# Last layers of a graph network: engine orders from a list scheduler, norm scales and biases folded into weights, sums on GpSimd

### What does this kernel compute?

```python
x = x + _L2_ffn_ref(_layernorm(x), ...)    # layer F: top 2 of 8 experts, 128 -> 341 -> 128
#   h = silu(x @ w1[e]) * (x @ w3[e]);  y = h @ w2[e];  out = sum of gates * y
x = x + _L3_gnn_ref(_layernorm(x), ...)    # layer G: dense graph convolution
#   A_hat = A + eye;  dis = (rowsum(A_hat) + EPS) ** -0.5
#   out = relu((dis * A_hat * dis) @ (H @ W.T + b) * mask)
x = x + _L3_ffn_ref(_layernorm(x), ...)    # layer H: top 2 of 8 experts, 128 -> 256 -> 128
#   xn = _layernorm(x) * gamma + beta;  logits = xn @ Wr + br
#   h = gelu(xn @ W1[e] + b1[e]);  y = h @ W2[e] + b2[e];  out = sum of w * y
```

### What does the change do?

- `Timetable` gives way to `Plan`: each phase is a task with an engine, a duration, what it waits for, a rank, and for some a PSUM bank that it takes or gives back. `solve` schedules them greedily, and each engine follows the order of the start times.
- `xF` and `xH` are paced: 16 expert tiles of F (18 pairs of H) are ranked into a stretch of 100 us beside the middle work of the other half, and the rest beside the dispatch that follows it. Norms between the layers run over pieces of 16 tiles, not 32.
- Biases and the affine norm go into weights: the first feature column of the normed rows is replaced by ones (by `dis` in G), `W[0]` is subtracted from the other rows, and row 0 holds the bias. gamma and beta of H are multiplied in (`FoldedAffine`, 5 small steps). The up bias and the one-row matmuls of H are gone; VectorE adds the down bias and multiplies by the gate instead of ScalarE (`finish`). H's up projection has two PSUM banks, not one.
- GpSimd adds the two expert results, the identity to the adjacency (one matmul of two in G is gone) and G's residual.
- Half of the tiles are normalised on ScalarE, half on VectorE.

```diff
-class Timetable:
-
...
-    def follow(self, programs):
-
-        for _, _, name, p, item in sorted(self.entries):
-            phase = programs[name].get(p) if name in programs else None
-            if phase is not None:
-                phase(item)
-
-
...
+class FoldedAffine:
+
+
...
+        for q in range(self.PARTS + 1):
+            w, row = ((self.part(self.w_up, q), self.part(self.first_row, q)) if q < self.PARTS
+                      else (logits.gate[:, :], logits.gate_b[:, :]))
+            self.bank.wait_written(dve, ("fold", q))
+            link(dve.tensor_scalar(w, w, gamma, None, ALU.mult))
+            yield
+            link(dve.scalar_tensor_tensor(w, row, self.minus[:, 0:1], w, ALU.mult, ALU.add))
+            dve.tensor_tensor(w[0:1, :], row[0:1, :], self.bank.bank[0:1, 0:w.shape[1]], ALU.add).then_inc(self.bank.read, 1)
+            self.bank.wait_read(dve, ("fold", q))
+            dve.sem_inc(self.ready, 1)
+            yield
...
 class GeluRun(ExpertRun):
...
@@ -2561,11 +2647,11 @@
 
         def up(p):
             pe.wait_ge(self.xT_ready, p + 1)
-            if p >= 1:
-                pe.wait_ge(self.h_ready, p)
+            if p >= 2:
+                pe.wait_ge(self.act_ready, p - 1)
...
@@ -2583,19 +2669,16 @@
         def down(p):
             pe.wait_ge(self.hT_ready, p + 1)
             if p >= 1:
-                pe.wait_ge(self.y_ready, p)
+                pe.wait_ge(self.down_read, p)
             for i in range(2):
                 e = experts.of(2 * p + i, 1)
                 for c, (f0, nf) in enumerate(m.chunks):
-                    nc.tensor.matmul(self.pY[:, i * D:(i + 1) * D], self.hT[p % 2][:, i, c, :],
-                                     self.w_down[:, bass.ds(e, 1), c, :].rearrange("p o d -> p (o d)"),
-                                     start=(c == 0), stop=False)
-                last = nc.tensor.matmul(self.pY[:, i * D:(i + 1) * D], self.ones[0:1, :],
-                                        self.b_down[0:1, bass.ds(e, 1), :].rearrange("p o f -> p (o f)"),
-                                        start=False, stop=True)
+                    last = nc.tensor.matmul(self.pY[:, i * D:(i + 1) * D], self.hT[p % 2][:, i, c, :],
+                                            self.w_down[:, bass.ds(e, 1), c, :].rearrange("p o d -> p (o d)"),
...
-            act.wait_ge(self.h_ready, p + 1)
+            act.wait_ge(self.up_done, p + 1)
             if p >= 2:
                 act.wait_ge(self.h_turned, p - 1)
-            nc.scalar.activation(self.act_h[p % 2], self.h[p % 2], ACT.Gelu).then_inc(self.act_ready, 1)
+            nc.scalar.activation(self.act_h[p % 2], self.pUp[p % 2][:, :].rearrange("p (i f) -> p i f", i=2),
+                                 ACT.Gelu).then_inc(self.act_ready, 1)
 
         def turn_h(p):
...
     def dve(self, dve):
-        m = self.m
         experts = TileExperts(dve, self.TILE_E, self.route.routed)
 
-        def activate(p):
+        def tails(p):
             if p == 0:
                 dve.wait_ge(self.loaded, self.n_loads)
             self.tails(dve, p)
-            dve.wait_ge(self.up_done, p + 1)
-            if p >= 2:
-                dve.wait_ge(self.act_ready, p - 1)
+
+        def finish(p):
+            u = p % self.SLOTS
+            self.slot_free(dve, p)
+            dve.wait_ge(self.down_done, p + 1)
             for i in range(2):
-                e = experts.of(2 * p + i, 0)
-                last = dve.tensor_tensor(self.h[p % 2][:, i, :], self.pUp[:, i * m.hidden:(i + 1) * m.hidden],
-                                         self.b_up[:, bass.ds(e, 1), :].rearrange("p o f -> p (o f)"), ALU.add)
-            last.then_inc(self.h_ready, 1)
-
-        return phases(None, None, None, None, activate)
+                e = experts.of(2 * p + i, 1)
+                last = dve.tensor_tensor(self.yc[p % 2][:, i, :], self.pY[:, i * D:(i + 1) * D],
+                                         self.b_down[:, bass.ds(e, 1), :].rearrange("p o f -> p (o f)"), ALU.add)
+            last.then_inc(self.down_read, 1)
+            dve.wait_ge(self.down_read, p + 1)
+            for i in range(2):
+                last = dve.tensor_scalar(self.y[u][:, i, :], self.yc[p % 2][:, i, :], self.weight[u][:, i:i + 1], None,
+                                         ALU.mult)
...
+    def pool(self, pool, h):
+        def add_both(g):
+            u = g % self.PARTS
+            pool.wait_ge(self.part_in[u], 32 * (g // self.PARTS + 1))
+            first, second = (self.part[u][:, k, :, :] for k in range(2))
+            pool.tensor_tensor(first, first, second, ALU.add).then_inc(self.both_ready, 1)
+
+        return phases(None, add_both)
+
     def dve(self, dve, h):
-        def add_first(g):
+        def add(g):
             u = g % self.PARTS
-            dve.wait_ge(self.part_in[u], 32 * (g // self.PARTS + 1))
-            dve.tensor_tensor(group(self.X, g), group(self.X, g), self.part[u][:, 0, :, :], ALU.add).then_inc(self.half_done, 1)
-
-        def add_second(g):
-            u = g % self.PARTS
...
+                pool.wait_ge(self.zeroed, 2)
+            pool.wait_ge(self.adjT_in[u], 32 * (g // 2 + 1))
+            adjT = self.adjT[u][:, :, :]
+            pool.tensor_tensor(adjT, adjT, bcast(self.ident[:, :].unsqueeze(1), [P, GT, P]), ALU.add).then_inc(self.self_added, 1)
+
+        def add(g):
+            pool.wait_ge(self.rectified, 2 * g + 2)
+            pool.tensor_tensor(group(self.X, g), self.dh[g % 2][:, :, :], group(self.X, g), ALU.add).then_inc(self.x_done, 1)
+
...
+            self.pL.wait_read(pe, ("G", g))
+            pe.wait_ge(self.self_added, g + 1)
             if g >= 1:
                 pe.wait_ge(self.rectified, 2 * g)
             for j in range(GT):
-                nc.tensor.matmul(self.pA[:, j * D:(j + 1) * D], self.adjT[g % 2][:, j, :], self.dh[g % 2][:, j, :],
-                                 start=True, stop=False)
-                last = nc.tensor.matmul(self.pA[:, j * D:(j + 1) * D], self.ident[:, :], self.dh[g % 2][:, j, :],
-                                        start=False, stop=True)
+                last = nc.tensor.matmul(self.pA[:, j * D:(j + 1) * D], self.adjT[g % 2][:, j, :], self.dh[g % 2][:, j, :],
+                                        start=True, stop=True)
             last.then_inc(self.agg_done, 1)
 
...
+                t = g * GT + j
+                last = dve.tensor_scalar(lnb[:, j, 1:D], X[:, t, 1:D], self.MEAN[:, t:t + 1], self.R[:, t:t + 1],
+                                         ALU.subtract, ALU.mult)
+            last.then_inc(self.first_ready, 1)
+
+        def evict(g):
+            self.pL.wait_written(dve, ("G", g))
+            if g >= 2:
+                dve.wait_ge(self.x_done, g - 1)
+            dve.tensor_copy(self.dh[g % 2][:, :, :], self.pL.bank[:, :].rearrange("p (t d) -> p t d", t=GT)
...
+    def solve(self):
+
+        waiting = {k: len(set(t["after"])) for k, t in self.tasks.items()}
+        users = {}
+        for k, t in self.tasks.items():
+            for d in set(t["after"]):
+                users.setdefault(d, []).append(k)
+        ready = {k: t["at"] for k, t in self.tasks.items()}
+        open_tasks = {}
+        for k, t in self.tasks.items():
+            if not waiting[k]:
+                open_tasks.setdefault(t["engine"], []).append(k)
+        free, self.start, held = {}, {}, {}
+        while True:
+            best = None
+            for engine, keys in open_tasks.items():
+                for k in keys:
+                    bank, turn = self.tasks[k]["takes"], self.tasks[k]["turn"]
+                    if (bank is not None and held.get(bank)) or (turn is not None and turn not in self.start):
+                        continue
+                    at = max(ready[k], free.get(engine, 0.0), self.free_banks.get(bank, 0.0))
+                    now = max(at, free.get(engine, 0.0))
+                    if best is None or (now, self.tasks[k]["rank"]) < best[0:2]:
+                        best = (now, self.tasks[k]["rank"], k)
+            if best is None:
+                break
+            now, _, k = best
+            t = self.tasks[k]
+            self.start[k] = now
+            free[t["engine"]] = now + t["lasts"]
+            open_tasks[t["engine"]].remove(k)
+            if t["takes"] is not None:
+                held[t["takes"]] = True
+            if t["gives"] is not None:
+                held[t["gives"]] = False
+                self.free_banks[t["gives"]] = now + t["lasts"] + HOP
+            for u in users.get(k, ()):
+                waiting[u] -= 1
+                hop = HOP if self.tasks[u]["engine"] != t["engine"] else 0.0
+                ready[u] = max(ready[u], now + t["seen"] + hop)
+                if not waiting[u]:
+                    open_tasks.setdefault(self.tasks[u]["engine"], []).append(u)
+        assert len(self.start) == len(self.tasks)
+        return self
+
+    def follow(self, programs):
+
```

(130 more changed lines are left out.)

596 lines of the change are left out of this document (353 added, 243 removed).

### Where does the old version spend its time?

One profiled execution on the slowest core, in us unless ns is written; L12 is line 12 of the kernel. 1 busy time (PEld: TensorE's weight loads), 2 busy tenths in 40 slices (PEclk: granted clock), 3 DMA queues, 4 the chain that ended last, 5 costly groups with the idle time before them and its releaser, 6 DMA issues. The chain is left out here.

```text
span 2402.4 us, 41069 instructions
## 1 busy us (share of the span) xinstructions
PE 1732.0 (72%) x10904; PEld 1379.3 (57%) x10904; DVE 1252.4 (52%) x3737; ACT 941.9 (39%) x2446; POOL 1000.0 (42%) x1019
## 2 busy tenths in 40 slices
PE   3999960089926994999465518999994088881994
PEld 2777660067725883999243516777873077760773
DVE  5999834168967674555587422225462045610322
ACT  2444431123305431444363105666663055430551
POOL 3999703724417000111010276774236622276442
PEclk9999955589967996999686558999997579875996
DMA  9940023211125101000001214224111221121524
GB/s 210 283 105 2 2 61 97 78 44 49 53 73 177 28 21 79 2 2 2 2 1 34 65 52 130 80 79 125 48 45 44 84 81 44 40 65 61 160 69 118
DMA packets 234025, 167.80 MB, mean 70 GB/s; under 512 B 45949, under 2 KB 218682, under 8 KB 232407
## 3 DMA queue, kind: packets, MB, share of 16 engines
q1 hardware_dynamic: 210423, 115.47, 19.3%
q0 software_dynamic: 23392, 49.71, 6.2%
HBM read 91.44 MB, written 78.59 MB: 71 GB/s over the span
## 5 line engine op out<-in xcount | busy, mean ns | idle before, releaser
L2662 POOL DMA_INDIRECT dram_H_result<-Z_y,Z_place x144 | 143.7, 998 | 237.1 <-ACT Z_y L2629 211.8
L2519 POOL DMA_INDIRECT dram_F_result<-Z_y,Z_place x144 | 142.8, 992 | 163.6 <-ACT Z_y L2490 144.3
L2507 DVE TENSOR_TENSOR Z_act_h<-Z_h,psum 128x341 f32<-128x341 f32 x144 | 73.6, 511 | 197.6 <-PE psum L2435 171.7
L2289 POOL DMA_INDIRECT dram_F_rows<-Z_XM,Z_F_rows x128 | 125.4, 980 | 97.9 <-DVE Z_F_rows L2248 59.2
L786 POOL TENSOR_TENSOR all_X<-all_X,all_L_ffn_bo 128x128 f32<-128x128 f32 x64 | 29.1, 455 | 324.1 <-DVE D_lnb L120 324.1
L2648 DVE TENSOR_TENSOR Z_h<-psum,Hw_b_up 128x256 f32<-128x256 f32 x144 | 54.8, 420 | 182.6 <-PE psum L2568 180.3
L2289 POOL DMA_INDIRECT dram_H_rows<-Z_XM,Z_H_rows x128 | 124.1, 969 | 39.0 <-issue 38.4
L116 DVE BATCH_NORM_STATS2 all_STATS<-all_X 128x6 f32<-128x128 f32 x512 | 120.4, 284 | 36.4 <-DVE all_X L409 10.3
L1805 POOL DMA_INDIRECT dram_B_result<-B_y,B_place x80 | 78.9, 986 | 131.2 <-DVE B_y L1792 89.7
L2558 PE MATMUL psum<-all_ident,Z_xt 128*128 128x128 f32 x144 | 32.2, 309 | 133.3 <-DMA Z_xt<-dram_H_rows 133.3
L351 POOL TENSOR_TENSOR A_k_wide<-A_qk,A_head_of 128x1024 f32<-128x1024 f32 x64 | 121.5, 1898 | 7.8 <-ACT A_qk L309 2.8
(11 more groups left out here) (419 smaller groups left out, 5067.5 us busy)
## 6 DMA issues: line engine op xcount, KB each, us to landing
dram_F_rows<-all_blank SPq DMA_DIRECT2D x1, 9504.0 KB, 56.3
dram_H_rows<-all_blank SPq DMA_DIRECT2D x1, 9504.0 KB, 78.0
Z_xt<-dram_F_rows SPq DMA_DIRECT2D x72, 132.0 KB
Z_xt<-dram_H_rows SPq DMA_DIRECT2D x72, 132.0 KB, 2.3
D_w<-in_L_ffn_Wr POOLq DMA_DIRECT2D x8, 1024.0 KB, 5.3
Z_part<-dram_F_result SPq DMA_DIRECT2D x32, 256.0 KB, 3.6
Z_part<-dram_H_result SPq DMA_DIRECT2D x32, 256.0 KB, 3.8
dram_B_rows<-all_blank SPq DMA_DIRECT2D x1, 5200.0 KB, 31.4
```

Source lines behind the costliest of these rows:

```text
L2289: pool.indirect_dma_start(self.rows.rearrange("n c -> (n c)").unsqueeze(1), bass.IndirectOffsetOnAxis(ap=self.ROWS[:, t, k:k + 1], axis=0) ...
L2507: dve.tensor_tensor(self.act_h[t % 2], self.h[t % 2], self.pGate[:, 0:m.hidden], ALU.mult).then_inc(self.act_ready, 1)
L2519: pool.indirect_dma_start(self.result, bass.IndirectOffsetOnAxis(ap=self.place[v][:, t % 2:t % 2 + 1], axis=0), self.y[u][:, t % 2, :], No ...
L2662: pool.indirect_dma_start(self.result, bass.IndirectOffsetOnAxis(ap=self.place[v][:, i:i + 1], axis=0), self.y[u][:, i, :], None, bounds_c ...
```

### How long did it take before?

| what | value |
|---|---|
| profiled execution | 2404.18 us, span 2402.4 us |
| PE busy | 1732.0 us (72%) |
| DVE busy | 1252.4 us (52%) |
| ACT busy | 941.9 us (39%) |
| POOL busy | 1000.0 us (42%) |
| start of layer F's logits | 1310 us |
| PE's granted clock, whole span | 0.83 of full speed |

### What did the forecast say?

The bound was to alternate between TensorE, 95% busy beside the middle work, and GpSimd alone sending rows to H. 2403 - 25 - 51 - 36 - 3 = 2288, with idle queue time closing 2280 us, range 2225 to 2340.

### Faster or slower?

New time over old: 0.9637, so faster.

The changed kernel takes 0.9637 of the time before, with a 95% interval of 0.958 to 0.9694, so 87 us (74 to 101) of 2404.57 us are gone. Its undisturbed runs are 2306.56, 2316.51 and 2324.31 us (median 2316.5; a fourth, 2805.91 us at a granted clock of 0.617, is left out of the ratio and pulls the median of all four to 2320.41). The profiled run is the first of them, span 2304.8 us.

The account below looks back on a forecast made before the run.

Parts of the forecast that it names:

- From 1610 us to H's start: F's middle work and the dispatch after it, 1610 to 1916 us: 306 us becomes 125 + 146 + 10 = 281, minus 25.
- The 10 us put beside it: 1610 us to H's start: 10 us added to 125 of middle and 146 of dispatch, to make 281.
- The 3 us that were to be saved ahead of it: Logits and route ahead: to save about 3 us.
- In H the forecast: H: 8 us start, 120 middle, 120 for 64 dispatches and 30 results, 5 landing replace 234 + 70: 253, minus 51.
- The last 36 pairs: H's last experts, 150 us before: 36 x 2.9 = 104 us and 10 of warm-up, minus 36.
- The tail: End of the kernel: its 32 us stays, with GpSimd's sum added to each wave of loads.
- Another 8 us: Idle queue time: a part of it will also close, taking the sum of 2288 us to 2280.
- The way to the other side: Full-clock static orders fit badly at TensorE clock 0.5; both middles take 200 us or more; near 2430 us; slower 0.06.

### Why was the prediction right in its direction and size, and where its terms were off?

In what follows, the middle is the adding, convolving, norming and routing of one half of the tokens, and the dispatch is GpSimd's sending of that half's rows to the experts of H. The smaller work is all of the change but the order: folded biases and norm, no one-row and no identity matmuls, a second bank for H's up projection, sums on GpSimd.

**The main cause.** The kernel is faster by 87 us mainly because each engine's queue has another order: fewer expert tiles stand among the middle work of the other half, so it is done sooner, and the rest stand beside GpSimd's dispatch, where TensorE had been idle. F's middle fell from 191 to 111 us, and in the dispatch after it TensorE worked 137 of 155 us, where it had worked 12 of 96. With the old hand order and all of the smaller work kept, the kernel took 2391 us, 0.9955 of before; with the scheduled order and nearly the old TensorE work, 2364 us, 0.9848; with both, 0.9637. So the smaller work alone is worth 11 us and the new order with nearly the old TensorE work 36; the other 40 of the 87 us come only with both together.

**What of the order.** The hand order with all of the smaller work and only the places of the experts changed took 0.9796, half of the 76 us between the hand order (0.9955) and the scheduled one (0.9637). The rest belongs to the finer order of the list scheduler, 42 us between these two traces. With nearly the same expert sends in it (20 and 18), F's middle took 136 us by hand and 111 us scheduled, while the dispatch after it took 146 and 155; H's start and middle took 138 and 118. Which part of the finer order did it (ScalarE against VectorE, the norm's pieces, the banks) was not separated and stays open; TensorE's granted clock in F's middle was 0.75 by hand and 0.86 scheduled, so some of the difference may be clock.

**From 1610 us to H's start the forecast was 281 us instead of 306.** It took 288 (1610 to 1898). The middle was put at 125 us and took 111. The 10 us put beside it were too few: the last tiles of F's first half and their landing took 22, until 1632. The dispatch was put at 146 us for 114 sends and took 155 with 118 operations of GpSimd, 64 of them dispatches and 54 results, four more than forecast, at 1.31 us each and not 1.28. The 3 us that were to be saved ahead of it did not come: F's first results were loaded at 1632 us, before at 1629.

**In H the forecast was 253 us instead of 304.** The step was right and its size low: from H's first up projection to the landing of the second half's rows it took 233 us (118 + 115), where 301 had been needed. The start and the middle took 118 us, not 128. The dispatch with its landing took 115 us, not 125, with 91 operations, 27 of them results and not 30, at 1.26 us.

**The last 36 pairs were to take 36 x 2.9 + 10 = 114 us.** This is the term that was mis-sized: they took 137 us, so 18 us were saved and not the forecast 36. The price of 2.9 us for a pair was a sound reading of TensorE's work, but the changed kernel ran at 3.63 us for a pair at full clock, because TensorE's order there is uneven: two up projections back to back, then two transposes that wait for one bank. With TensorE's four phases given 2.93 us in the plan instead of 2.48 and these pairs paced at 2.95 instead of 2.56, its order became even, a pair took 2.93 us and the stretch 124. The forecast took for granted that an order made by a scheduler would be as dense as the hand order; it was denser where the engines were lightly loaded (111 and 118 us in the two middles, against 136 and 138 by hand with the same places) and looser where TensorE was saturated (3.63 us for a pair against 2.95 by hand). Over the whole stretch the hand order took 136 us all the same: in its first 60 us, at a granted clock of 0.83, it had 238 records, 4.5 us for a pair.

**The tail was to stay.** It grew from 30 to 37 us. GpSimd's sum now stands in the chain of each wave of loads. The chain after has it between two loads:

```profile
2270.66 3.65 DMA Z_part<-dram_H_result
2274.38 1.26 POOL Z_part L2789
2277.36 3.82 DMA Z_part<-dram_H_result
2281.25 1.27 POOL Z_part L2789
```

(start, us, what). VectorE did the same addition in 0.69 us before, in line with the second one; the load of the next wave waits for the buffer. But this made little of the growth: from the first of these loads to be issued to the end of the last addition it is 23 us, and was 22. After the last addition the kernel before ended in 6.2 us and the changed one in 11.5, and every kernel run here with its body needed 10 to 11.5. What these 5 us are stays open.

The Trainium skill, GPSIMD Engine Reference, section "Elementwise — side-by-side cycle accounting", gives about 2.6 cycles for an element of a sum of two tensors on GpSimd, and works an example at 1.2 GHz; for 512 elements a partition an estimate from it is 1.11 us, without the dispatch of the instruction. The trace has 1.29 us as the mean of 32, 0.18 us above it.

**Another 8 us were to come from idle queue time that closes.** Nothing showed it, and the sum without it, 2288 us, was nearer. The profiled run, 2304.8 us, is 17 us above that sum, and the median, 2316.5 us, another 12: the new kernel scatters over 18 us. That the sum came so near is in part luck, as its errors cancel: H's stretches gave 17 us more than forecast, the last pairs 18 less, F's stretch 7 less, the part ahead 3 less, and the tail cost 7.

**The way to the other side did not come.** It said that the static orders would fit badly where TensorE is at half clock. In the dispatch of H's second half TensorE's granted clock was 0.61, a mix of its 2.4 and 1.2 GHz, after 118 us at 0.96, and it was busy 65 of 115 us. This cost little, since GpSimd sets the pace there: with 22 us more of TensorE work in that stretch its length stayed 115 us. Where an order did fit badly, in the last pairs, TensorE was at full clock.

### What carries over to other kernels?

- Where every engine has a fixed order of two interleaved streams, the ratio in which they are interleaved weighs heavily on the time of the shorter one: in the hand order F's middle took 206 us with 65 expert sends in it and 136 us with 20. It is not all, as the scheduled order took 135 us with 37. Count for each stretch which engine is saturated, and move the other stream's pieces to where that engine is not the one they need: here from a middle with TensorE at 97% to GpSimd's dispatch, where TensorE had stood at 12%.
- Saved work is worth what the stretch it lies in lets through: with TensorE's saving taken back under the new order, the last pairs took 36 us longer, H's middle 19 and the dispatch after it nothing. Under the old order the smaller work was worth 11 us in all, as F's stretches lost 17 of what H's had gained.
- A list scheduler wants durations and a pace that hold at saturation. With TensorE entered 15% too fast and paced to match, the order came out in bursts that cost 0.7 us for each 2.9 us of work; but a local mend shifts the order elsewhere (the stretch fell by 13 us and the time stayed), so compare the stretches as well as the total.

### What did the hardware show that was not expected?

- One late load held three engines for its whole length, as their orders are fixed. In the hand order with the late weight loads, one tile's rows came 26.5 us late by TensorE's wait, and ScalarE (27.1) and VectorE (25.9) stood for the same time. The Trainium skill, TensorE: Matmul & The Clock Gate, section "Architectural detail: the array is 16× 32×32, not 1× 128×128", says that the queues of ScalarE and VectorE are strictly first in, first out. The waits of 27.1 and 25.9 us are in line with that, but do not prove it, as TensorE, whose results both engines use, stood as well. With the same weight loads issued ahead of F's experts the time fell from 2420 to 2391 us.
- GpSimd's indirect DMAs, where they follow one another, kept a pitch of 1.26 to 1.30 us: 0.96 to 1.00 us and 0.30 us of issue, both in the dispatch of the kernel before, where TensorE is 12% busy, and in that of the changed kernel, where it is 89% busy.
- With the scheduled order, moving expert tiles between the middle and the dispatch was free over a range of 19 tiles: 1.26 us more for each in the one, 1.42 us less in the other.
